# Gated cross-attention block with a mixture of experts: warm-up, tables, low parts and first tile rearranged

### What is the reference?

```python
def _wkv(time_decay, time_first, k, v):        # a recurrence over the sequence, per channel
    w = -jnp.exp(time_decay)
    u = time_first
    def step(carry, kv_t):
        aa, bb, pp = carry
        kt, vt = kv_t
        ww = u + kt
        q = jnp.maximum(pp, ww)
        e1 = jnp.exp(pp - q)
        e2 = jnp.exp(ww - q)
        y_t = (e1 * aa + e2 * vt) / (e1 * bb + e2)
        ww2 = pp + w
        q2 = jnp.maximum(ww2, kt)
        e1b = jnp.exp(ww2 - q2)
        e2b = jnp.exp(kt - q2)
        return (e1b * aa + e2b * vt, e1b * bb + e2b, q2), y_t
    ...

def _L0_ffn_ref(...):                          # 8 experts of 128, top 2, and a shared one
    logits = x @ gate_w.T
    probs = jax.nn.softmax(logits.astype(jnp.float32), axis=-1)
    rw, sel = jax.lax.top_k(probs, TOP_K)
    rw = rw / rw.sum(axis=-1, keepdims=True)
    combine = jnp.zeros((T, NUM_EXPERTS), x.dtype).at[jnp.arange(T)[:, None], sel].add(rw)
    down = jnp.einsum('td,ebd->teb', x, wd) + bd[None]
    h = _gelu(down) * combine[:, :, None]
    expert_out = jnp.einsum('teb,edb->td', h, wu) + combine @ bu
    shared = _gelu(x @ ws_d.T + bs_d) @ ws_u.T + bs_u
    return (expert_out + shared).reshape(B, S, D)

x = x + jnp.tanh(g_xattn[0]) * _wkv(..., _layernorm(x), ctx_2048)
x = x + jnp.tanh(g_ffn[0]) * _L0_ffn_ref(_layernorm(x), ...)
```

### Which lines change?

Eight things are done together.

- The 8 products on the identity ahead of the first transposes, which waited for the small inputs, become 9 products on a tile of zeros that GpSimd sets first; the wait for the small inputs comes behind them.
- The small inputs are loaded from SyncE's queue, behind the first tile of x, not from ScalarE's.
- The first tile's exponentials run in the table set that also holds tanh; tanh and the load of the set with the logarithm come behind the first tile's scale-and-copy steps. Half 0 of the decay row is written by VectorE.
- On ScalarE, the last copy of weights of group 1 goes ahead of the split of tile 0's normalized rows. On VectorE, the product with tile 1's context goes behind two of the low parts of the down weights.
- The low parts of the up weights (raw minus high, nine of 128x512) are computed by VectorE. They were a negated copy by ScalarE and three accumulating transfers by GpSimd's queue.
- The high parts of the up weights are copied earlier; in tiles 0 to 2 the first reciprocal of the next tile goes ahead of a copy of h.
- In tile 0 the transposes of y and of the normalized rows stand one up product earlier on TensorE.
- The last tile's output is finished and stored in two halves of columns.

```diff
@@ -22,7 +22,7 @@
 SLOT = P + 1
 KB = 64
 SPLIT_UP = 3
-Y_AFTER, NORM_AFTER = [6, 5, 5], [9, 8, 8]
+Y_AFTER, NORM_AFTER = [5, 5, 5], [8, 8, 8]
 EPS = 1e-5
 
 
@@ -127,6 +127,7 @@
         HALVES, WHOLE = [(0, 2), (2, NC)], [(0, NC)]
         PARTS = [HALVES] + [WHOLE] * (NT - 1)
         CUTS = [HALVES] * NT
+        ENDS = [WHOLE] * (NT - 1) + [HALVES]
 
         def count_to(of, t, part=-1):
 
@@ -138,6 +139,9 @@
 
         def cuts_to(t, part=-1):
             return count_to(CUTS, t, part)
+
+        def ends_to(t, part=-1):
+            return count_to(ENDS, t, part)
 
         def low_to(t, g):
 
@@ -151,13 +155,13 @@
         out_done = [sem(f"out_done{t}") for t in range(NT)]
         wd_hi_done, wd_lo_done = [sem(f"wd_hi_done{g}") for g in range(NG)], sem("wd_lo_done")
         wd_neg_done, wd_sum_done = sem("wd_neg_done"), sem("wd_sum_done")
-        wu_hi_done, wu_neg_done = sem("wu_hi_done"), sem("wu_neg_done")
-        wu_lo_done = [sem(f"wu_lo_done{g}") for g in range(NG)]
+        wu_hi_done, wu_lo_done = sem("wu_hi_done"), sem("wu_lo_done")
         bu_zero, bu_hi_done, bu_done = sem("bu_zero"), sem("bu_hi_done"), sem("bu_done")
         bd_zero, bd_hi_done, bd_lo_done, bd_done = sem("bd_zero"), sem("bd_hi_done"), sem("bd_lo_done"), sem("bd_done")
         pm_done, comb_zero, parts_zero = sem("pm_done"), sem("comb_zero"), sem("parts_zero")
         u_split, tanh_done, tg_done = sem("u_split"), sem("tanh_done"), sem("tg_done")
-        decay_step, scales_done, decay_row_done = sem("decay_step"), sem("scales_done"), sem("decay_row_done")
+        decay_step, scales_done = sem("decay_step"), sem("scales_done")
+        decay_row_done = [sem(f"decay_row_done{half}") for half in range(2)]
         row_zero = sem("row_zero")
         mhalf_done, share0_done = sem("mhalf_done"), sem("share0_done")
         bn1_done, mv1_done, ve1_done = sem("bn1_done"), sem("mv1_done"), sem("ve1_done")
@@ -199,6 +203,7 @@
                              w_up[:, PER_G * g * C:PER_G * (g + 1) * C]).then_inc(wu_in[g], 16)
 
             load_x(0)
+            sp.dma_start(sm[:, :], smalls).then_inc(small_in, 16)
             load_ctx(0)
             load_x(1)
             load_ctx(1)
@@ -216,17 +221,19 @@
             load_x(3)
             load_ctx(3)
             for t in range(NT):
-                sp.wait_ge(fin_done, t + 1)
-                sp.dma_start(out_d[t], xs[:, t, :]).then_inc(out_done[t], 16)
+                for part, (a, b) in enumerate(ENDS[t]):
+                    at = slice(a * P, b * P)
+                    sp.wait_ge(fin_done, ends_to(t, part))
+                    sp.dma_start(out_d[t][:, at], xs[:, t, at]).then_inc(out_done[t], 16)
             for t in range(NT):
-                sp.wait_ge(out_done[t], 16)
+                sp.wait_ge(out_done[t], 16 * len(ENDS[t]))
 
         @block.tensor
         def _(pe):
-            def keep_warm(n):
+            def keep_warm(n, w=ident):
 
                 for _ in range(n):
-                    nc.tensor.matmul(up_ps[:, 0:P], ident, ident, start=True, stop=True)
+                    nc.tensor.matmul(up_ps[:, 0:P], w, w, start=True, stop=True)
 
             def front_part(t, half, k):
                 src = (cv, pk)[k]
@@ -365,14 +372,15 @@
                 if g == NG - 1:
                     add_shares(t)
                 if t == SPLIT_UP:
-                    pe.wait_ge(wu_lo_done[g], 16)
+                    pe.wait_ge(wu_lo_done, PER_G * (g + 1))
                 for i in at:
                     last = nc.tensor.matmul(up_ps[:, :], h_hi[:, i, :], wu_lo[:, i, :], start=False,
                                             stop=(i == NH - 1))
                 last.then_inc(up_done, 1)
 
+            pe.wait_ge(parts_zero, 1)
+            keep_warm(9, parts[:, 0:2, :, :].rearrange("p t k e -> p (t k e)").bitcast(F32))
             pe.wait_ge(small_in, 16)
-            keep_warm(8)
             transpose_first()
             keep_warm(26)
             transpose_y(0)
@@ -428,7 +436,7 @@
                 at = slice(2 * half, 2 * half + 2)
                 nc.scalar.activation(decay_row[:, at, :, 1:SLOT],
                                      decay[:, at].unsqueeze(2).unsqueeze(3).to_broadcast([P, 2, 2, P]),
-                                     ACT.Copy).then_inc(decay_row_done, 1)
+                                     ACT.Copy).then_inc(decay_row_done[half], 1)
 
             def scan_copy(t, half):
 
@@ -515,31 +523,24 @@
                 act.wait_ge(wu_in[i // PER_G], 16)
                 nc.scalar.activation(wu_hi[:, i, :], wu_raw[:, i, :], ACT.Copy).then_inc(wu_hi_done, 1)
 
-            def up_negate(i):
-                act.wait_ge(wu_in[i // PER_G], 16)
-                nc.scalar.activation(wu_lo[:, i, :], wu_raw[:, i, :], ACT.Copy, scale=-1.0).then_inc(wu_neg_done, 1)
-
-            nc.scalar.dma_start(sm[:, :], smalls).then_inc(small_in, 16)
             nc.scalar.preload_act_table_set(EXP_TANH)
             act.wait_ge(small_in, 16)
-            nc.scalar.activation(th2[:, :], sm[:, O_GX:O_GX + 2], ACT.Tanh).then_inc(tanh_done, 1)
-            nc.scalar.preload_act_table_set(LN_EXP)
             nc.scalar.activation(rate[:, :], sm[:, O_TD:O_TD + NC], ACT.Exp).then_inc(decay_step, 1)
             act.wait_ge(decay_step, 1)
             nc.scalar.activation(decay[:, :], rate[:, :], ACT.Exp, scale=-1.0).then_inc(decay_step, 1)
             exp_k(0)
             act.wait_ge(u_split, 2)
             nc.scalar.activation(s_old[:, :], s_old[:, :], ACT.Exp, scale=-1.0).then_inc(scales_done, 1)
-            nc.scalar.activation(s_new[:, :], s_new[:, :], ACT.Exp).then_inc(scales_done, 1)
-            act.wait_ge(decay_step, 2)
-            decay_rows(0)
             act.wait_ge(scales_done, 1)
             scan_copy(0, 0)
+            nc.scalar.activation(s_new[:, :], s_new[:, :], ACT.Exp).then_inc(scales_done, 1)
             scan_copy(0, 1)
             decay_rows(1)
+            nc.scalar.activation(th2[:, :], sm[:, O_GX:O_GX + 2], ACT.Tanh).then_inc(tanh_done, 1)
+            nc.scalar.preload_act_table_set(LN_EXP)
+            reciprocals(0, 0)
             act.wait_ge(bd_in, 16)
             nc.scalar.activation(bd_hi[:, :], bd_raw[:, :], ACT.Copy).then_inc(bd_hi_done, 1)
-            reciprocals(0, 0)
             down_high(0, 0)
             reciprocals(0, 1)
             down_high(0, 1)
@@ -548,8 +549,8 @@
             down_high(2, 1)
             down_negate(2, 1)
             down_high(1, 0)
+            down_high(1, 1)
             norm_hi(0)
-            down_high(1, 1)
             exp_k(1)
             nc.scalar.preload_act_table_set(GELU_TANH)
             act.wait_ge(bu_in, 16)
@@ -564,8 +565,8 @@
             h_out(0, 0)
             gelu(0, 2)
             nc.scalar.preload_act_table_set(LN_EXP)
+            reciprocals(1, 0)
             h_out(0, 1)
-            reciprocals(1, 0)
             reciprocals(1, 1)
             exp_k(2)
             nc.scalar.preload_act_table_set(GELU_TANH)
@@ -574,51 +575,43 @@
             scan_copy(2, 0)
             scan_copy(2, 1)
             norm_hi(1)
+            up_high(0)
+            up_high(1)
             gelu(1, 0)
             gate_tanh(1)
+            up_high(2)
             gelu(1, 1)
-            up_high(0)
             h_out(1, 0)
             gelu(1, 2)
             nc.scalar.preload_act_table_set(LN_EXP)
+            reciprocals(2, 0)
             h_out(1, 1)
-            reciprocals(2, 0)
             reciprocals(2, 1)
             exp_k(3)
             nc.scalar.preload_act_table_set(GELU_TANH)
             shares_copy(1)
             h_out(1, 2)
-            up_negate(0)
+            up_high(3)
             scan_copy(3, 0)
             scan_copy(3, 1)
             norm_hi(2)
-            up_high(1)
-            up_negate(1)
-            up_high(2)
+            up_high(4)
+            up_high(5)
             gelu(2, 0)
             gate_tanh(2)
-            up_negate(2)
             gelu(2, 1)
-            up_high(3)
             h_out(2, 0)
             gelu(2, 2)
             nc.scalar.preload_act_table_set(LN_EXP)
+            reciprocals(3, 0)
             h_out(2, 1)
-            reciprocals(3, 0)
             reciprocals(3, 1)
             nc.scalar.preload_act_table_set(GELU_TANH)
-            up_negate(3)
             shares_copy(2)
             h_out(2, 2)
-            up_high(4)
-            up_negate(4)
-            up_high(5)
-            up_negate(5)
-            norm_hi(3)
             for i in range(6, NH):
                 up_high(i)
-            for i in range(6, NH):
-                up_negate(i)
+            norm_hi(3)
             gelu(3, 0)
             gate_tanh(3)
             gelu(3, 1)
@@ -654,6 +647,13 @@
                     dve.wait_ge(p_done, parts_to(t, part))
                     V.tensor_tensor(cv[:, t, at], cv[:, t, at], pk[:, t, at], ALU.mult).then_inc(pv_done, 1)
 
+            def decay_rows(half):
+                at = slice(2 * half, 2 * half + 2)
```

(43 more changed lines are left out.)

### What did one profiled run look like?

How to read it: one execution, slowest core, us unless ns; L and a number is a source line. 1 busy time by engine, 2 the same in 40 slices (tenths; PEclk the granted TensorE clock), 3 DMA queues, 4 the chain that set the end, 5 groups by cost and what they waited for, 6 DMA issues and landing times.

```text
span 98.5 us, 1383 instructions; the slowest of 8 cores (96.7 to 98.5 us)
## 1 busy us (share of the span) xinstructions
PE 86.7 (88%) x443; PEld 67.7 (69%) x443; DVE 66.3 (67%) x166; ACT 60.8 (62%) x121; POOL 14.3 (15%) x34
## 2 busy tenths in 40 slices
PE   0299995989999899889999899999989799999960
PEld 0299993967996346489955357998434399988830
DVE  5444999886989997787965969499197257360130
ACT  5296689759688992512499967365999394152000
POOL 3020420360030005202100020051000504100000
PEclk9999999999999999999999999999999999888886
DMA  1989999989400880000100000008900296950002
GB/s 36 233 242 267 314 312 293 377 294 207 86 0 6 210 315 5 0 7 0 75 32 0 0 0 0 0 0 215 207 10 0 43 215 171 210 110 0 0 0 106
DMA packets 3480, 11.32 MB, mean 115 GB/s; under 512 B 439, under 2 KB 594, under 8 KB 3474
## 3 DMA queue, kind: packets, MB, share of 16 engines
q1 hardware_dynamic: 2690, 8.02, 26.5%
q0 software_dynamic: 640, 3.16, 15.8%
q10 hardware_dynamic: 144, 0.07, 0.3%
HBM read 7.04 MB, written 1.05 MB: 82 GB/s over the span
## 4 chain that ended last, share of the span: by engine, by line
PE 52%; DVE 27%; ACT 9%; issue 4%; DMA 4%; POOL 1%; DVEq 0%; ACTq 0%
PE up_ps L348 10%; PE down_ps L289 7%; PE down_ps L304 7%; PE down_ps L296 7%; DVE nd L677 5%; PE up_ps L229 4%; DMA sm<-smalls 4%; DVE wd_lo L759 3%; DVE nd L686 3%; DVE recip L698 3%; PE hT_ps L321 2%; PE up_ps L370 2%; PE up_ps L361 2%; PE front_ps L234 2%; PE up_ps L364 2%
## 5 line engine op out<-in xcount | busy, mean ns | idle before, releaser
L348 PE MATMUL up_ps<-wu_raw,h_all 128*128 128x512 f32 x54 | 25.5, 593 | 0.0
L229 PE MATMUL up_ps<-sm 128*128 128x128 f32 x98 | 13.4, 300 | 4.2 <-DMA sm<-smalls 4.2
L229 PEld LDWEIGHTS up_ps<-sm 128*128 128x128 f32 x98 | 12.9, 215 | 4.2 <-DMA sm<-smalls 4.2
L348 PEld LDWEIGHTS up_ps<-wu_raw,h_all 128*128 128x128 f32 x54 | 9.4, 190 | 6.6 <-issue 6.2
L304 PE MATMUL down_ps<-wd_lo,n_hi 128*128 128x384 f32 (+1 forms) x48 | 12.0, 354 | 0.0
L289 PE MATMUL down_ps<-wd_hi,n_hi 128*128 128x384 f32 (+1 forms) x48 | 11.1, 352 | 0.9 <-ACT n_hi L459 0.8
L470 ACT ACTIVATE act_h<-down_ps 128x384 f32<-128x384 f32 x12 | 5.9, 493 | 8.6 <-DVE lg L736 4.6
L677 DVE TENSOR_TENSOR_SCAN nd<-decay_row,nd 128x516 f32<-128x516 f32 x8 | 9.8, 1228 | 1.7 <-ACT nd L440 1.4
L296 PE MATMUL down_ps<-wd_hi,n_lo 128*128 128x384 f32 (+1 forms) x48 | 10.6, 343 | 0.0
L289 PEld LDWEIGHTS down_ps<-wd_hi,n_hi 128*128 128x128 f32 x48 | 8.5, 190 | 2.5 <-issue 2.5
L440 ACT ACTIVATE nd<-front_ps,s_old 128x256 f32<-128x256 f32 x16 | 6.3, 476 | 4.3 <-PE front_ps L234 4.3
(11 more groups left out here) (99 smaller groups left out, 146.0 us busy)
## 6 DMA issues: line engine op xcount, KB each, us to landing
wu_raw<-w_up SPq DMA_DIRECT2D x3, 768.0 KB, 13.9
wu_lo<-wu_raw POOLq DMA_DIRECT2D x3, 768.0 KB, 5.8
wd_raw<-w_down SPq DMA_DIRECT2D x2, 768.0 KB, 11.4
xs<-x SPq DMA_DIRECT2D x4, 256.0 KB, 5.8
cv<-ctx SPq DMA_DIRECT2D x4, 256.0 KB, 6.1
out<-xs SPq DMA_DIRECT2D x4, 256.0 KB, 2.7
wd_raw<-w_down SPq DMA_DIRECT2D x1, 784.0 KB, 8.0
wd_lo<-wd_raw POOLq DMA_DIRECT2D x1, 768.0 KB, 6.0
```

What stands on the lines that cost most here:

```text
L229: nc.tensor.matmul(up_ps[:, 0:P], ident, ident, start=True, stop=True)
L348: mm = nc.tensor.matmul(up_ps[:, :], h_all[:, i, :], wu_raw[:, i, :], start=(i == 0), stop=(i == NH - 1))
```

### How long did it take before?

| what | value |
|---|---|
| time, median of 3 runs | 101.35 us (99.84 to 101.42) |
| the profiled execution: its time | 100.3 us |
| its span, slowest core (core 5) | 98.5 us; the others 96.7 to 98.3 |
| granted clock | 1.000 on six cores, 0.971 and 0.966 on cores 4 and 5 |
| PE busy | 86.7 us (88%) |
| DVE busy | 66.3 us (67%) |
| ACT busy | 60.8 us (62%) |
| POOL busy | 14.3 us (15%) |
| chain that ended last | PE 52%, DVE 27%, ACT 9%, issue 4%, DMA 4% |

### Did it help?

Run time went down by 4.1%.

The changed kernel takes 95.72 us (median of 4 runs, 95.62 to 96.03); the kernel before, run beside it, gave 99.84 to 101.42. The ratio of the two is 0.9588 with a 95% interval of 0.9555 to 0.9621: 4.1% faster. A few executions are slower than the others, and the ratios here leave them out: one of 106.62 us among the experiments, in which four cores had a granted clock of 0.83 to 0.86, and two of the kernel before, 101.35 and 101.42, whose clock is not on record. Thirteen later executions of the kernel before took 99.45 to 100.22 (medians of 99.94 and 99.89 in two groups), so about 99.9 is what it takes, and not the 101.35 that the prediction started from. The prediction said 99.0, range 97.3 to 100.9.

What follows compares the result with a forecast made beforehand. TensorE was taken as busy for most of the span, waiting at three places. Gains 0.7 + 0.9 + 0.7 - 0.3 + 0.1 = 2.1 us, or 2.4, from 101.35 gave 99.25 or 98.95; taken 99.0, range 97.3 to 100.9.

Steps and rivals of the forecast that it cites:

- the start: First tile's front: warm-up on zeros lets the first scale-and-copy start 1.1 us earlier, less about 0.4; net 0.7 us gained.
- tanh and a table load: Between the first tile's copy and the first reciprocal on ScalarE: they give back about 0.4 us of the start's gain.
- The first weights: Low parts on VectorE: moving the context product and weight copy removes waiting; routing and next scan come 0.8 to 1.0 earlier.
- The reciprocals: Later tiles: swapping ScalarE's copy of h and the reciprocals gives at most 0.49 us each, 0.7 together.
- The up weights: Nine subtractions added to VectorE, 6.2 us at most, mostly in idle time; charged 0.3 us.
- The end: Last tile: two half finises let the store start 0.3 us earlier, but two issues follow each other; 0.1 gained.
- The rival of the forecast: VectorE's 6.2 us delay tiles 2 and 3; with 4 on the path, 103.5 us; slower by over 2%: 0.07.

### Why was the prediction wrong in size: the direction held, the sum was half of what was gained?

The change makes the kernel 4.1% faster, 95.72 us against about 99.9. The forecast was 99.0 us from 101.35, a gain of 2.35 us or 2.3%. The cause of the gain is that TensorE's and VectorE's waits at four places are gone, one behind the other on the one chain that sets the end: the start (1.27 us at the median core), the low parts of the first weights (0.77), the order of tile 0's last up products (0.80) and the reciprocals of tiles 2 and 3 (0.69), with 0.10 at the end; together 3.6 us. TensorE's busy time did not change (86.7 and 86.2 us). The step of the forecast that failed is its sum over the waits: it had no term for the order of tile 0's products on TensorE, which gave 0.80, and it put the start at a net 0.7, where 1.27 came, because it took off 0.4 for tanh and a table load that cost nothing and did not count the earlier landing of x (0.37). It also started from a time that was 1.4 us too long.

- **The base.** The forecast started from the median of three runs, 101.35 us; the other two were 101.42 and 99.84, and the profiled execution took 100.3. Thirteen later runs lay between 99.45 and 100.22. The same 2.35 us from 99.9 would have been about 97.5. This is 1.4 of the 3.3 us of error. The hint was there: the profiled execution was 1 us below the median, and even it had a granted clock of 0.97 on two cores, and 0.88 on them from 79 to 91 us, where the other six had 1.00. On these two the stage from tile 3's first down product to the last finish took 16.2 and 16.3 us, on the six 14.8 to 14.9. That the same made the runs of 101.35 and 101.42 long is likely but not shown.
- **The term that was missing: tile 0's order.** The forecast gave no term to the transposes of tile 1's normalized rows moving ahead of the last up product. With them put behind it again the kernel took 96.73 us, 1.0 more. TensorE then waits 0.78 us for ScalarE's split of these rows (0.60), and in the changed kernel the bias product and the last up product run in that time. The row was there in the trace of the kernel before, on every core (here core 5):

```profile
41.51 0.60 ACT L459 ACTIVATE n_hi<-down_ps 128x512 fp32r<-128x512 f32 x1 [1.17 <-PE down_ps L267]
42.26 0.96 PE L289 MATMUL down_ps<-wd_hi,n_hi 128*128 128x392 f32 x4 [0.78 <-ACT n_hi L459]
```

  Putting the rows alone back cost 1.06 us in this part of the kernel; together with the earlier transposes of y, for which TensorE waits 0.26 us at its weight loads, the move gives 0.80.
- **The start, 0.7 forecast, 1.27 measured.** The wait taken away was sized about right: 1.1 was forecast to the first scale-and-copy, and the stage from the exponential to that copy went from 2.77 to 1.86 us. With the warm-up again behind the small inputs the kernel took 96.59 us and the stage 2.66, so 0.80 of the 0.91 are the warm-up's. Two steps failed beside it. The forecast took 0.4 back for tanh and a table load ahead of the first reciprocal; the stage from the copy to tile 0's transposes took 11.40 us before and 11.41 after, so nothing was given back. And x lands 0.37 us earlier (3.98 to 3.61), because the small inputs are no longer loaded beside it from another queue: with them on ScalarE's queue again the landing was at 3.96, and in the six profiles with them behind x at 3.50 to 3.79.
- **Why tanh and the table load are free.** ScalarE's timeline in the changed kernel (core 1):

```profile
9.74 0.64 ACT L437 ACTIVATE decay_row<-decay 128x512 f32<-128x512 f32 x1
10.26 0.21 ACT L539 ACTIVATE th<-sm 128x2 f32<-128x2 f32 x1
10.49 1.28 ACT L540 ACT_TABLE_LOAD   x1
11.78 0.42 ACT L457 ACTIVATE recip<-nd 128x256 f32<-128x256 f32 x1
...
13.50 0.40 ACT L457 ACTIVATE recip<-nd 128x256 f32<-128x256 f32 x1
```

  The first reciprocal is done at 12.65 and VectorE, busy with the scan's second half until 13.27, does not want it sooner. The second waits for that half of the scan and starts at 13.50, with the load long over. The load took 1.28 us and the next instruction began 0.01 us behind it. The Trainium skill, "ScalarE: Activation LUTs", section "What ACT_TABLE_LOAD costs", gives about 1283 ns for the load, which the trace bears out, and a further 1380 ns of drain for each switch, which it does not show: the switch to this set, from the end of tanh to the start of the logarithm, took 1.31 us in all.
- **The first weights, 0.8 to 1.0 forecast, 0.77 measured.** Right. With the old order the kernel took 96.55 us, VectorE waited 0.81 us for an exponential that ran behind a copy of weights, and the stage was again 8.60 us, not 7.83.
- **The reciprocals, 0.7 forecast, 0.30 and 0.39 measured.** Right: the swap of the reciprocal and the copy of h takes away TensorE's wait for y (on core 0 it was 0.42 and 0.39 us in tiles 2 and 3, and is 0 and 0.03). With the copies of h in front again these two stages took 0.38 and 0.37 us longer, and the kernel 96.91 us.
- **The up weights, a charge of 0.3 forecast, 0 measured.** By taking 99.0 the forecast had already given most of this charge back. With the low parts made by ScalarE's negated copies and three accumulating transfers again, the kernel took 95.86 us and every stage behind the first copy was the same to 0.02 us. So the 5.8 us more on VectorE lie whole in its idle time: of its 2.00 us before a quotient 0.42 are left. One subtraction took 0.683 us, as the row of 0.69 that it was sized by. The Trainium skill, "VectorE: DVE Perf Modes", section "The TRN2 errata", gives (N+151)/0.96 ns for a float32 add of two tensors, 691 ns at N = 512; for this subtraction the trace agrees to about 1%.
- **The end, 0.1 forecast, 0.10 measured.** Right in size; no run puts the halved finish and store back alone, so the cause rests on the stage's time.
- **The slowest core.** The stages sum to 3.7 us for the median core, and the span of the slowest core fell by 4.1. In the kernel before, the slowest core ended 0.2 to 1.3 us behind the median one; after, 0.1 to 0.6. The loads bear on this: with the small inputs on ScalarE's queue again the slowest core ended 0.6 to 1.6 us behind in four executions. That the landing of x is what spreads the cores is seen in one profile only: x landed from 3.64 to 4.61 us, and the core where it landed last ended last, at 95.2.
- **The rival of the forecast**, that 4 of the 6.2 us on VectorE would delay scans and quotients (103.5 us), fell with the charge for them.

In sum: the terms of the forecast that were taken from waits in the trace (0.9, 0.7 and the 1.1 of the start), and the 0.1 of the end, came within 0.2 us; the two deductions for work moved into an engine's list (0.4 and 0.3) were both zero; one wait of 0.78 us in the trace and the landing of x (0.37) were not counted.

### What carries over to other kernels?

Go through the idle time of the engine that bounds the kernel row by row, and ask of each part of a change, even of a changed number in an order list, which of these waits it fills; here five waits of 0.3 to 0.9 us stood one behind the other on one chain, and their sum was the result. Work that moved into another engine's list cost nothing here where that engine waits for somebody else behind it: look for the wait behind the new instruction before charging its duration. Take the base from the executions that agree with each other, with the granted clock beside them, and not from the middle one of three that lie 1.5 us apart.

### What did the runs show of the hardware that was not expected?

- A load issued at the same time from another queue delayed the one that was waited for: with 73 KB of small inputs issued at 0.72 us from ScalarE's queue beside 256 KB of x, x landed at a median of 3.96 and 3.98 us; issued 0.45 us later behind x on the same queue, x landed at 3.50 to 3.79 in six profiles, and the small inputs were in use no later (medians of 3.76 to 4.09, after 4.17 and 4.14).
- The first transposes ran at either rate with the same warm-up ahead of them: the four groups of two instructions took 0.63 to 0.68 us each on cores 1, 4 and 5 of the changed kernel and 0.38 to 0.44 on cores 0, 2, 6 and 7. The granted clock that the profile gives for 6 to 9 us was 1.00 on both, so it does not show this difference; the durations do. Only on core 3, whose transposes passed from the fast rate to the slow one, does it fall, to 0.50 of full speed between 8 and 9 us. TensorE's idle time ahead of the transposes does not order the cores: it was 0.96 us on core 4 (slow) and 1.49 us on core 2 (fast).
